# The tail of a graph layer with a routed mixture of experts, its last routing, expert groups and takes in another order

## The chip, the cores and the metric

The kernel runs as one program on one core of one Trainium2 chip. The metric is device time in microseconds (us) of one execution, the median of three. The core has TensorE (PE) with its weight loads (PEld), VectorE (DVE), ScalarE (ACT), GpSimd (POOL) and SyncE (SP). SP, ACT and POOL issue DMAs. Engines run their own instructions in program order and wait for each other on semaphores, so an instruction that waits holds all behind it on its engine.

## The reference, cut to what matters

12500 nodes with 256 features, 212500 edges sorted by destination.

```python
def layernorm(x): return (x - mean(x)) / sqrt(var(x) + 1e-5)

# graph layer
HW = layernorm(x) @ gnn_W
x = x + segment_sum(edge_weight[:, None] * HW[dst], src, 12500) + gnn_b

# mixture of 8 experts, 2 for each node
xn = layernorm_ffn(layernorm(x)) * gamma + beta
logits = xn @ Wr + br
top_vals, top_idx = top_k(logits, 2)
w_full = one_hot(top_idx) * softmax(top_vals)
for e in range(8):
    h = gelu(xn @ W1[e] + b1[e])          # 256 -> 512, exact gelu
    y += (h @ W2[e] + b2[e]) * w_full[..., e]
x = x + y
```

## The kernel before, in words

The first 530 us sort the edges into lists, one for each tile of 128 nodes, and compute `features` (HW). The rest is a software pipeline over 98 tiles, which go in 49 pairs.

**Gathers and sums.** For each tile POOL issues 19 indirect DMAs, each of 128 rows of `features` (`gather_tile`, L586). DVE builds one-hot matrices with the edge weights (`onehots`, L894), and PE sums a tile by 19 products (`sum_tile`, L1392, semaphore `s_agg`). `residual_sum` (L905) and `norms` (L914 to L934, two rounds of statistics, with a square root on ACT in each, `stds`, L1199) make the tokens of the pair. PE transposes them (`transpose_tokens`, L1403), ACT copies them (`move_tokT`, L1206), PE makes the router's product (`router`, L1412), DVE adds the bias (`scores`, L939).

**Routing.** The pairs are cut into seven parts of 6, 8, 8, 8, 7, 7 and 5 pairs, numbered 0 to 6. When a part's logits are there, `route` on DVE picks two experts for each node (L980 to L991), waits for an exponential on ACT (`weigh`, L1250) to make the two weights (L1000 to L1002), makes a histogram (L1009 to L1012), waits for PE's prefix sums over it (`count`, L1467 and L1468), and works out each token's slot and each group's expert (L1016 to L1037, semaphore `s_routed`). Only then can POOL send the part's tokens to `expert_in` (`send_pairs`, L598; four instructions for each pair, 20 for the last part).

**Expert groups.** A group is 256 slots that all belong to one expert; there are 147, and 130 to 146 belong to the last part. For each group SP loads its rows and its b2 (`load_group`, L421 and L425: the rows wait until the group two before has been transposed, the b2 until the one two before has been used). PE transposes (`expert_T`, L1282), DVE copies (`move_xT`, L947), PE multiplies by W1 (`expert_up`, L1442), ACT does the gelu (L1230) and copies the next weights (L1220), PE multiplies by W2 (`expert_down`, L1455), DVE adds b2 (`add_b2`, L955), and ACT stores the result (`store_y`, L1236). `experts(g)` on PE is T(g), down(g - 1), up(g); on DVE it is the copy for g and the add for g - 1.

**Takes and finals.** For each pair POOL fetches its four sets of expert rows (`take`, L627, four instructions; they go through a ring of `YR` = 9 pairs, so pair j waits for the final of pair j - 9). The first take of a part waits until all groups of the part are stored. SP loads the pair's residual (`load_final`, L450, ring of 12), DVE adds the weighted rows (`final`, L1049, 1.75 us for a pair), SP stores the result (`store_final`, L460).

**The tail.** The order is written out by hand. Pair steps 0 to 48 mix sums with up to four expert groups; in step 48 these are groups 117 to 120, two of them ahead of the sum of tile 97 on PE and two behind it. The 26 groups 121 to 146 are left for the tail. The constants `TOKENS_AT`, `ROUTER_AT` and `COUNT_AT` say behind which tail group PE does the last pair's transposes, router product and prefix sums. On DVE `route` calls `beside` in five places, and each call does one more group with the finals that `finals_by` allots to it (three for two groups). `TAKES_FIRST` = 12 pairs are taken ahead of the last part's sends. SP loads the residuals of 12 pairs behind the loads of groups 121 and 122.

Of the kernel before, what the change touches and what calls it, by code (L numbers as in the profile page):

```python
# [9 lines left out]
ALU = mybir.AluOpType  # L10
# [36 lines left out]
def ceil_div(a, b):  # L47
    return -(-a // b)
# [28 lines left out]
def gnn_moe(nc, x, src, dst, edge_weight, gnn_W, gnn_b, gamma, beta, Wr, br, W1, b1_cols, W2, b2, out):  # L77
# [3 lines left out]
    NE, _, H = W1.shape  # L81
# [4 lines left out]
    TILES = ceil_div(N, P)  # L86
# [47 lines left out]
    for p in range(PAIRS):  # L134
# [5 lines left out]
        g += m  # L140
    TAIL_GROUPS = list(range(g, GROUPS))
    RING, YR, OR = 11, 9, 12
# [9 lines left out]
    with ctx:  # L152
# [156 lines left out]
        LAST_PAIR = PAIRS - 1  # L309
        T0G, TAILS = TAIL_GROUPS[0], len(TAIL_GROUPS)  # L310
        TOKENS_AT, ROUTER_AT, COUNT_AT, ROUTED_AT = 1, 2, 5, 6
        TAKES_FIRST = 12

        def finals_by(n):

            return min(max(0, min((3 * n - 1) // 2, TAKES_FIRST), (3 * n - 6) // 2), PARTS[-2][0])

        def halves(groups):
            k = ceil_div(len(groups), 2)
            return groups[:k], groups[k:]  # L320
# [21 lines left out]
        def _(sp):  # L342
# [144 lines left out]
            for g in TAIL_GROUPS[:2]:  # L487
                load_group(g)
            sp.wait_ge(s_agg, TILES)
            for j in range(OR):  # L490
                load_final(j)
            store_residual(LAST_PAIR)
            STORED = 4

            def finish_pairs(a, b):
                for j in range(a, b):
                    store_final(j)
                    if OR <= j + OR - STORED < PAIRS:
                        load_final(j + OR - STORED)
            for n in range(TAILS):  # L500
                finish_pairs(finals_by(n), finals_by(n + 1))
                if n + 2 < TAILS:
                    load_group(TAIL_GROUPS[n + 2])
# [148 lines left out]
        def _(dve):  # L652
# [309 lines left out]

            def route(part, beside=lambda: None):

# [33 lines left out]
                dve.wait_ge(s_exp, part + 1)  # L998
                g1, g2 = gate[:, 0, t0:t0 + nt], gate[:, 1, t0:t0 + nt]
                step(v.tensor_scalar(m1[:, 0:nt], m2[:, 0:nt], 1.0, None, ALU.add))  # L1000
                step(v.reciprocal(g1, m1[:, 0:nt]))
                step(v.tensor_tensor(g2, m2[:, 0:nt], g1, ALU.mult))  # L1002


                ww = kt + 1
                rd = rdata.rearrange("p e t -> p (e t)")[:, 0:NE * ww]
                rr, rc_ = rreset[:, 0:NE * ww], rcum.rearrange("p e t -> p (e t)")[:, 0:NE * ww]
                rd3, rr3, rc3 = (z.rearrange("p (e t) -> p e t", e=NE) for z in (rd, rr, rc_))
# [4 lines left out]
                dve.sem_inc(s_rhist, 1)  # L1013
                dve.wait_ge(s_rprefix, part + 1)
                first_, end_ = rsmall[:, 1, :], rsmall[:, 2, :]
# [21 lines left out]
                step(v.tensor_copy(group_ids[0:1, G0[part]:G0[part] + ng], gf))  # L1037
                dve.sem_inc(s_routed, 1)

            def final(j):  # L1040
# [16 lines left out]
            for p in range(PAIRS):  # L1057
# [13 lines left out]
                for i, (_, b) in enumerate(PARTS):  # L1071
                    if b == p:
                        route(i)
                if p < LAST_PAIR:
# [3 lines left out]

            left = iter(range(TAILS))

            def beside():

                n = next(left)
# [5 lines left out]
            beside()  # L1089
            norms(LAST_PAIR)  # L1090
            for _ in range(1, ROUTER_AT):
                beside()
            scores(LAST_PAIR)
            route(len(PARTS) - 1, beside)
            for _ in range(TAILS - ROUTED_AT):
                beside()
            add_b2(GROUPS - 1)
# [5 lines left out]
        def _(act):  # L1103
# [148 lines left out]
            for p in range(PAIRS):  # L1252
# [9 lines left out]
                for g in after_:  # L1262
                    experts(g)
            experts(T0G)
            stds(LAST_PAIR)
            for n in range(1, TOKENS_AT):
                experts(TAIL_GROUPS[n])
            move_tokT(LAST_PAIR)
            for n in range(TOKENS_AT, COUNT_AT - 1):
                experts(TAIL_GROUPS[n])  # L1270
            weigh(len(PARTS) - 1)
            for n in range(COUNT_AT - 1, TAILS):
                experts(TAIL_GROUPS[n])
            store_y(GROUPS - 1)
# [3 lines left out]
        def _(pe):  # L1278
# [191 lines left out]
            for p in range(PAIRS):  # L1470
# [14 lines left out]
                for g in after_:  # L1485
                    experts(g)
            for n, g in enumerate(TAIL_GROUPS):
                experts(g)
                if n + 1 == TOKENS_AT:
                    transpose_tokens(LAST_PAIR)  # L1490
                if n + 1 == ROUTER_AT:
                    router(LAST_PAIR)
                if n + 1 == COUNT_AT:
                    count(len(PARTS) - 1)
            expert_down(GROUPS - 1)
# [27 lines left out]
```

## Time and profile before

| | us |
|---|---|
| median of 3 runs | 3438.13 |
| lowest and highest | 3436.27, 3444.58 |
| the profiled execution | 3438.56 |
| its span, first to last instruction | 3436.7 |
| busy: PE, DVE, ACT, POOL | 2540.7, 1713.5, 781.2, 2336.9 |
| last gather of edge features ends | 3112.7 |
| sum of tile 97 starts, ends | 3121.9, 3130.1 |
| last part's sends start | 3216.2 |

Rows of a timeline give start and duration in us, the engine and line, the operation, the tensors written and read, and how many instructions of the kind follow each other; in square brackets stands how long the engine had been idle ahead of them and what ended that. An L with a number is a line of the kernel before. POOL's DMA instructions count as busy while it works out their descriptors, not while the bytes move.

### The profile page before, as it was taken

Reading aid. Unit: us, or ns where it says so; the run is one execution under the profiler, and the core shown is the slowest. Engines: PE = TensorE matmul, PEld = TensorE weight load, DVE = VectorE, ACT = ScalarE, POOL = GpSimd, SP = SyncE. Lnnn points to the kernel's source line nnn. Section 1 sums busy time; section 2 is a strip of 40 time slices with the busy share of each in tenths; the row PEclk is TensorE's granted clock in tenths of the full one; section 3 lists DMA queues with packets and bytes.
Section 4 is the critical chain, followed back from the end, with each engine's and each line's share of the span. In section 5 each row is a group of like instructions: output and inputs, shape, how many; then the busy total and the mean of one; then the engine's idle time right before and its main releaser. Section 6 shows DMA issues by size and latency. Waiting matters only on the chain.

```text
span 3436.7 us, 43551 instructions
## 1 busy us (share of the span) xinstructions
PE 2540.7 (74%) x13562; PEld 2187.5 (64%) x13562; DVE 1713.5 (50%) x4625; ACT 781.2 (23%) x1728; POOL 2336.9 (68%) x2396
## 2 busy tenths in 40 slices
PE   5888862545458776689866898679886888598894
PEld 5777762434357665578655777568775777487773
DVE  9999993343334343344443444434452444333444
ACT  3444420000012121122211222122221222123231
POOL 2333336777777777777777777777777777776477
PEclk8999986767689888899978999889998998899997
DMA  4555504444345443455534555445554555456687
GB/s 139 177 173 176 173 19 121 139 142 143 109 138 163 139 147 124 143 163 156 163 128 138 162 161 160 133 143 170 163 153 137 164 148 157 132 170 190 184 278 240
DMA packets 355716, 529.14 MB, mean 154 GB/s; under 512 B 65547, under 2 KB 279201, under 8 KB 355537
## 3 DMA queue, kind: packets, MB, share of 16 engines
q0 software_dynamic: 112288, 299.43, 29.0%
q1 hardware_dynamic: 190515, 176.17, 16.7%
q10 hardware_dynamic: 52734, 51.35, 4.5%
q8 instruction: 89, 1.46, 0.2%
q14 instruction: 90, 0.74, 0.1%
HBM read 379.43 MB, written 147.30 MB: 153 GB/s over the span
## 4 chain that ended last, share of the span: by engine, by line
POOL 56%; issue 25%; DVE 9%; PE 8%; DMA 1%; ACT 0%; ACTq 0%; SPq 0%; DVEq 0%; POOLq 0%
POOL U L586 49%; POOL expert_in L598 6%; PE ps L1455 3%; PE ps L1442 3%; DVE U L790 2%; DVE U L782 1%; PE ps L1392 1%; POOL U L627 1%; DVE small L733 1%; DMA U<-expert_in 1%; DVE U L700 1%; DVE U L1049 0%; DVE U L752 0%; DVE U L788 0%; DVE U L757 0%
## 5 line engine op out<-in xcount | busy, mean ns | idle before, releaser
L586 POOL DMA_INDIRECT U<-features,U x1862 | 1789.5, 961 | 573.1 <-issue 566.4
L1392 PE MATMUL ps<-U 128*128 128x256 f32 x3724 | 957.7, 423 | 630.2 <-DMA U<-features,U 630.0
L1392 PEld LDWEIGHTS ps<-U 128*128 128x128 f32 x3724 | 796.6, 216 | 779.6 <-DMA U<-features,U 649.2
L1455 PE MATMUL ps<-U 128*128 x2352 | 541.9, 384 | 21.6 <-ACT U L1230 16.8
L1442 PE MATMUL ps<-U 128*128 128x256 f32 x2352 | 534.4, 380 | 17.6 <-DVE U L947 15.7
L894 DVE TENSOR_SCALAR U<-iota_row,U 128x128 f32<-128x128 f32 x1862 | 487.9, 360 | 25.2 <-PE ps L1392 24.1
L1442 PEld LDWEIGHTS ps<-U 128*128 128x128 f32 x2352 | 447.2, 190 | 82.4 <-DVE U L947 21.8
L1455 PEld LDWEIGHTS ps<-U 128*128 128x128 f32 x2352 | 438.2, 191 | 90.6 <-issue 36.4
L1230 ACT ACTIVATE U<-ps,U 128x256 f32<-128x256 f32 x588 | 241.3, 471 | 947.6 <-PE ps L1442 947.0
L947 DVE COPY U<-ps 128x512 f32<-128x512 f32 x147 | 101.5, 690 | 620.8 <-PE ps L1282 616.6
L539 POOL DMA_INDIRECT edge_lists<-U,list_at x128 | 164.9, 1289 | 357.4 <-issue 215.4
L955 DVE TENSOR_TENSOR U<-ps,U 128x512 f32<-128x512 f32 x147 | 101.5, 690 | 416.4 <-PE ps L1455 416.4
L598 POOL DMA_INDIRECT expert_in<-U,slot x196 | 191.3, 976 | 87.4 <-issue 59.4
L627 POOL DMA_INDIRECT U<-expert_out,slot x196 | 189.5, 967 | 74.8 <-issue 58.8
L1307 PE MATMUL ps<-U 128*98 128x162 bf16 x1664 | 160.7, 256 | 84.5 <-DVE U L790 75.0
L1307 PEld LDWEIGHTS ps<-U 128*98 128x98 bf16 x1664 | 149.3, 141 | 98.9 <-issue 95.0
L1206 ACT ACTIVATE U<-ps 128x512 f32<-128x512 f32 x49 | 29.3, 597 | 644.2 <-PE ps L1282 644.2
L1282 PE MATMUL ps<-ident,U 128*128 128x128 f32 (+1 forms) x984 | 150.5, 283 | 27.4 <-DVE U L934 16.9
L1220 ACT ACTIVATE U<-U 128x1024 f32 x147 | 156.0, 1061 | 7.1 <-issue 6.0
L1282 PEld LDWEIGHTS ps<-ident,U 128*128 128x128 f32 (+1 forms) x984 | 120.0, 148 | 46.3 <-DVE U L934 20.9
L1297 PE MATMUL ps<-U 128*128 128x312 bf16 (+11 forms) x1536 | 138.4, 239 | 0.0
L1230 ACT ACT_TABLE_LOAD x48 | 61.6, 1283 | 331.1 <-PE ps L1442 331.1
(150 smaller groups left out, 1915.7 us busy)
## 6 DMA issues: line engine op xcount, KB each, us to landing
expert_in<-zeros SPq DMA_DIRECT2D x74, 512.0 KB, 6.0
U<-expert_in SPq DMA_DIRECT2D x147, 256.0 KB, 4.0
expert_out<-U ACTq DMA_DIRECT2D x147, 256.0 KB, 3.1
U<-features,U POOLq DMA_INDIRECT x1862
U<-in_b SPq DMA_DIRECT2D x147, 128.0 KB, 3.7
residual<-U SPq DMA_DIRECT2D x49, 256.0 KB, 3.8
U<-residual SPq DMA_DIRECT2D x49, 256.0 KB, 5.3
U<-in_x SPq DMA_DIRECT2D x25, 500.0 KB
```

The lines of the kernel that those rows point to most:

```text
L539: q.indirect_dma_start(out=edge_lists, out_offset=bass.IndirectOffsetOnAxis(ap=list_at[b][0:TILES, 0:1], axis=0), in_=listed[b][0:TILES, : ...
L586: q.indirect_dma_start(out=gathered[:, s * CPT + c, :], out_offset=None, in_=features[:, :], in_offset=bass.IndirectOffsetOnAxis(ap=src_ro ...
L598: q.indirect_dma_start(out=expert_in[:, :], out_offset=bass.IndirectOffsetOnAxis(ap=slot[0:n, 2 * j + t, k:k + 1], axis=0), in_=tok_ring[0 ...
L627: q.indirect_dma_start(out=y_ring[r][0:n, 2 * t + k, :], out_offset=None, in_=expert_out[0:G0[part_of(j) + 1] * GT, :], in_offset=bass.Ind ...
L894: last = v.tensor_scalar(onehot_w[:, s * CPT + c, :], iota_row[:, :], row_f[:, u:u + 1], edge_wf[:, u:u + 1], ALU.is_equal, ALU.mult)
L1220: a.activation(W1g.rearrange("p k h -> p (k h)"), W1_all[:, bass.ds(e * (KD * H), KD * H)], ACT.Copy).then_inc(s_w1, 1)
L1230: a.activation(hT[:, k, :], ps[:, HB + k // 2, GT * (k % 2):GT * (k % 2) + GT], ACT.Gelu, bias=b1_all[:, bass.ds(e * KH + k, 1)]).then_inc ...
L1282: return nc.tensor.transpose(out_, in_, ident[0:n, 0:n])
L1307: last = mm(ps[0:TILES, 4 + s % 2, 0:2 * MW], oh[par][:, s * BC + c, :], M_bf[:, s * BC + c, :], start=(c == 0), stop=(c == BC - 1))
L1392: last = mm(ps[:, AGG + s, 0:D], onehot_w[:, s * CPT + c, :], gathered[:, s * CPT + c, :], start=(c == 0), stop=(c == CPT - 1))
L1442: last = mm(ps[:, HB + k // 2, GT * (k % 2):GT * (k % 2) + GT], W1g[:, j, k * P:(k + 1) * P], xT[:, j, :], start=(j == 0), stop=(j == KD - 1))
L1455: last = mm(ps[:, YB, j * D:(j + 1) * D], hT[:, k, j * P:(j + 1) * P], W2_all[:, bass.ds(e * (KH * D) + k * D, D)], start=(k == 0), stop=( ...
```

## The change

The computation is the same, and every engine executes the same work. Only its order changes, from pair step 48 on.

- Two groups, 119 and 120, leave step 48 for the tail list, which then has 28 groups. In step 48 PE does group 117, the sum of tile 97, and group 118.
- In the tail PE's order is written out: group 119; T(120); token transposes; down(119); router product; up(120); T(121); prefix sums (`count`); down(120); up(121); then groups 122 to 146.
- DVE does the residual sum, the copy for 119, the norms, the add for 118, the copy for 120, the add for 119, the scores; then `choose` (the picking and the histogram of `route`), the copy for 121, `place` (slots and groups), the add for 120, and `gates` (the two weights). Finals begin at group 122.
- ACT's exponential comes behind group 120.
- POOL takes 6 pairs ahead of the last sends.
- SP loads residuals of 6 pairs, group 121, stores the last residual, loads group 122, and loads six more residuals.
- `finals_by` allots two finals to each of groups 122 to 124, none to the next two, and then 13 for 8 groups.

```diff
-    TAIL_GROUPS = list(range(g, GROUPS))
+    TAIL_GROUPS = STEP_GROUPS[-1][2:] + list(range(g, GROUPS))
+    STEP_GROUPS[-1] = STEP_GROUPS[-1][:2]
...
-        TOKENS_AT, ROUTER_AT, COUNT_AT, ROUTED_AT = 1, 2, 5, 6
-        TAKES_FIRST = 12
+        TAKES_FIRST = 6
...
-            return min(max(0, min((3 * n - 1) // 2, TAKES_FIRST), (3 * n - 6) // 2), PARTS[-2][0])
+            return min(max(0, min(2 * (n - 3), TAKES_FIRST)) + max(0, (n - 7) * 13 // 8), PARTS[-2][0])
...
 # SP
-            sp.wait_ge(s_agg, TILES)
-            for j in range(OR):
-                load_final(j)
-            store_residual(LAST_PAIR)
...
+            sp.wait_ge(s_agg, TILES)
+            for j in range(OR // 2):
+                load_final(j)
+            load_group(TAIL_GROUPS[2])
+            store_residual(LAST_PAIR)
+            load_group(TAIL_GROUPS[3])
+            for j in range(OR // 2, OR):
+                load_final(j)
...
 # DVE
-            residual_sum(LAST_PAIR)
-            beside()
-            norms(LAST_PAIR)
-            for _ in range(1, ROUTER_AT):
-                beside()
-            scores(LAST_PAIR)
-            route(len(PARTS) - 1, beside)
-            for _ in range(TAILS - ROUTED_AT):
-                beside()
+            last = len(PARTS) - 1
+            residual_sum(LAST_PAIR)
+            move_xT(TAIL_GROUPS[0])
+            norms(LAST_PAIR)
+            add_b2(TAIL_GROUPS[0] - 1)
+            move_xT(TAIL_GROUPS[1])
+            add_b2(TAIL_GROUPS[0])
+            scores(LAST_PAIR)
+            choose(last)
+            move_xT(TAIL_GROUPS[2])
+            place(last)
+            add_b2(TAIL_GROUPS[1])
+            gates(last)
+            assert finals_by(3) == 0
+            for n in range(3, TAILS):
+                experts(TAIL_GROUPS[n])
+                for j in range(finals_by(n), finals_by(n + 1)):
+                    final(j)
...
 # PE
-            for n, g in enumerate(TAIL_GROUPS):
+            experts(TAIL_GROUPS[0])
+            expert_T(TAIL_GROUPS[1])
+            transpose_tokens(LAST_PAIR)
+            expert_down(TAIL_GROUPS[0])
+            router(LAST_PAIR)
+            expert_up(TAIL_GROUPS[1])
+            expert_T(TAIL_GROUPS[2])
+            count(len(PARTS) - 1)
+            expert_down(TAIL_GROUPS[1])
+            expert_up(TAIL_GROUPS[2])
+            for g in TAIL_GROUPS[3:]:
                 experts(g)
```

The same change as the built programs have it, at three places. Lines of the changed kernel are its own. First POOL, from the last gathers (`features`) over the first takes (`expert_out`) and the last part's sends (`expert_in`) to the end, before:

```order
L586 DMA U<-features,U 128x256 x114
L627 DMA U<-expert_out,slot 128x256 x48
L598 DMA expert_in<-U,slot 37888x256 x20
L627 DMA U<-expert_out,slot 128x256 x146
L627 DMA U<-expert_out,slot 84x256 x2
```

and now:

```order
L590 DMA U<-features,U 128x256 x114
L631 DMA U<-expert_out,slot 128x256 x24
L602 DMA expert_in<-U,slot 37888x256 x20
L631 DMA U<-expert_out,slot 128x256 x170
L631 DMA U<-expert_out,slot 84x256 x2
```

24 take instructions have moved behind the 20 sends.

Second SP, from the load of group 120 on, before and with the loads of groups 121 and 122 between (L421 loads a group's rows, L425 its b2, L450 a pair's residual, L442 stores the last residual, L460 stores a result):

```order
L417 TENSOR_LOAD group_ids
L417 ISA x2
L421 DMA U<-expert_in 128x2x256
L425 ISA
L425 DMA U<-in_b 128x256
L450 DMA U<-residual 128x2x256 x12
L442 DMA residual<-U 128x2x256
L460 DMA out<-U 128x2x256
```

and now, where the first row is the b2 of group 120 and the group loads are those of 121 and 122:

```order
L425 DMA U<-in_b 128x256
L450 DMA U<-residual 128x2x256 x6
L417 TENSOR_LOAD group_ids
L417 ISA x2
L421 DMA U<-expert_in 128x2x256
L425 ISA
L425 DMA U<-in_b 128x256
L442 DMA residual<-U 128x2x256
L417 TENSOR_LOAD group_ids
L417 ISA x2
L421 DMA U<-expert_in 128x2x256
```

The load of group 121 stood ahead of all residual loads and stands behind six of them; the other six follow behind group 122.

Third PE, round the prefix sums of the last part (over `rsmall`), with the semaphores that each row waits for; before, between up(124) and T(125):

```order
L1442 MATMUL ps<-U 128x256 x7
L1467 MATMUL ps<-rsmall,lower 128x8 [waits s_rhist]
L1468 MATMUL ps<-rsmall,ones 128x8
L1424 TENSOR_LOAD group_ids
L1424 ISA x2
L1282 MATMUL ps<-ident,U 128x128 [waits s_xT,s_ld10]
```

and now, between T(121) and down(120):

```order
L1457 MATMUL ps<-U 128x256 x7
L1439 TENSOR_LOAD group_ids
L1439 ISA x2
L1297 MATMUL ps<-ident,U 128x128 [waits s_xT,s_ld11]
L1297 MATMUL ps<-ident,U 128x128 x3
L1482 MATMUL ps<-rsmall,lower 128x8 [waits s_rhist]
L1483 MATMUL ps<-rsmall,ones 128x8
L1470 ISA [waits s_y,s_h]
```

The prefix sums have moved ahead by four groups less a transpose, and now stand behind a T that waits for its load (`s_ld11`).

## Rows read from the trace of the kernel before

**Rows 1.** The page: busy time by engine; the chain that ended last, by engine.

```profile
PE 2540.7 (74%) x13562; PEld 2187.5 (64%) x13562; DVE 1713.5 (50%) x4625; ACT 781.2 (23%) x1728; POOL 2336.9 (68%) x2396
...
POOL 56%; issue 25%; DVE 9%; PE 8%; DMA 1%; ACT 0%; ACTq 0%; SPq 0%; DVEq 0%; POOLq 0%
```

**Rows 2.** Waits from 3112 to 3437 us: total, times, longest.

```profile
POOL expert_in L598 <- DVEq L1038: 28.0, 1, 28.0
...
POOL U L627 <- DVE U L1049: 13.2, 2, 9.3
...
PE ps L1282 <- DMA U<-expert_in: 9.0, 6, 7.2
```

**Rows 3.** Timeline of POOL: first take, 25th take, first send, and takes behind.

```profile
3112.98 0.95 POOL L627 DMA_INDIRECT U<-expert_out,slot  x1 [0.30 <-issue]
...
3142.99 0.95 POOL L627 DMA_INDIRECT U<-expert_out,slot  x1 [0.30 <-issue]
...
3216.19 1.00 POOL L598 DMA_INDIRECT expert_in<-U,slot  x1 [27.98 <-DVEq L1038]
...
3241.98 0.98 POOL L627 DMA_INDIRECT U<-expert_out,slot  x1 [0.30 <-issue]
...
3405.13 1.01 POOL L627 DMA_INDIRECT U<-expert_out,slot  x1 [0.30 <-issue]
...
3429.47 0.96 POOL L627 DMA_INDIRECT U<-expert_out,slot  x1 [0.31 <-issue]
```

**Rows 4.** PE: timeline, and a stretch: us, busy, granted clock, DMA share, GB/s.

```profile
3114.08 0.63 PE L1282 MATMUL ps<-ident,U 128*128 128x128 f32 x4
...
3121.86 8.37 PE L1392 MATMUL ps<-U 128*128 128x256 f32 x38
...
3166.28 1.97 PE L1282 MATMUL ps<-ident,U 128*128 128x128 f32 x8 [12.11 <-DVE U L934]
...
3203.83 0.59 PE L1467 MATMUL ps<-rsmall,lower 128*128 128x8 f32 x2 [3.02 <-DVEq L1013]
...
3247.26 1.12 PE L1282 MATMUL ps<-ident,U 128*128 128x128 f32 x4 [7.17 <-DMA U<-expert_in]
...
3257.77 3.72 PE L1455 MATMUL ps<-U 128*128 x16 [0.69 <-ACT U L1230]
...
3256.48:3381.04 124.56, 115.25 (x542) 1.00 0.87 271
```

**Rows 5.** Stretches of DVE: choose (four pieces, sum), place (two, sum), norms.

```profile
sum 4.89, DVE 4.16; mean DVE 1.04
...
sum 4.11, DVE 3.63; mean DVE 1.82
...
3159.07:3166.25 7.18, 6.15 (x18) 0.50 1.07 364
```

**Rows 6.** Timeline of ACT: a table load for the square root; the last store.

```profile
3156.18 1.28 ACT L1199 ACT_TABLE_LOAD   x1
...
3395.11 0.37 ACTq L1236 DMA_DIRECT2D expert_out<-U  x1
```

**Rows 7.** SP: timeline; then landings of sends, group loads and stores, 3112 to 3437.

```profile
3152.07 8.76 SPq L450 DMA_DIRECT2D U<-residual  x12
...
3166.65 0.47 SPq L460 DMA_DIRECT2D out<-U  x1
3167.95 0.37 SPq L421 DMA_DIRECT2D U<-expert_in  x1
...
DMA to landing us min/median/max: 2.4/2.4/5.6
...
DMA to landing us min/median/max: 3.1/4.6/6.1
...
DMA to landing us min/median/max: 2.2/4.5/7.6
```

More of the change, by code:

```diff
@@ L309, in gnn_moe @@
         LAST_PAIR = PAIRS - 1
-        T0G, TAILS = TAIL_GROUPS[0], len(TAIL_GROUPS)
-        TOKENS_AT, ROUTER_AT, COUNT_AT, ROUTED_AT = 1, 2, 5, 6
-        TAKES_FIRST = 12
+        TAILS = len(TAIL_GROUPS)
+        TAKES_FIRST = 6
         def finals_by(n):
-            return min(max(0, min((3 * n - 1) // 2, TAKES_FIRST), (3 * n - 6) // 2), PARTS[-2][0])
+            return min(max(0, min(2 * (n - 3), TAKES_FIRST)) + max(0, (n - 7) * 13 // 8), PARTS[-2][0])
         def halves(groups):
-            k = ceil_div(len(groups), 2)
+            k = min(2, ceil_div(len(groups), 2))
             return groups[:k], groups[k:]
@@ L499, in finish_pairs @@
                         load_final(j + OR - STORED)
+            sp.wait_ge(s_agg, TILES)
[6 more added lines that the diff above has]
+                load_final(j)
             for n in range(TAILS):
                 finish_pairs(finals_by(n), finals_by(n + 1))
-                if n + 2 < TAILS:
+                if 4 <= n + 2 < TAILS:
                     load_group(TAIL_GROUPS[n + 2])
@@ L961, in experts, with prefix_views, choose @@
                     add_b2(g - 1)
-            def route(part, beside=lambda: None):
+            def prefix_views(kt):
+                ww = kt + 1
+                rd = rdata.rearrange("p e t -> p (e t)")[:, 0:NE * ww]
+                rr, rc_ = rreset[:, 0:NE * ww], rcum.rearrange("p e t -> p (e t)")[:, 0:NE * ww]
+                rd3, rc3 = (z.rearrange("p (e t) -> p e t", e=NE) for z in (rd, rc_))
+                return rd3, rr, rd, rc_, rc3, ww
+            def choose(part):
                 a, b = PARTS[part]
@@ L997, in route @@
                         step(v.tensor_scalar(z, z, real_row[:, 0:1], None, ALU.mult))
[L998 to L1008, printed above, removed]
+                rd3, rr, rd, rc_, rc3, ww = prefix_views(kt)
+                rr3 = rr.rearrange("p (e t) -> p e t", e=NE)
                 step(v.tensor_copy(rd3[:, :, 1:ww], oh12[:, 0:kt, :].rearrange("p t e -> p e t")))
@@ L1013, in route, with place @@
                 dve.sem_inc(s_rhist, 1)
+            def place(part):
+                a, b = PARTS[part]
+                t0, nt = 2 * a, 2 * (b - a)
+                kt = 2 * nt
+                rd3, rr, rd, rc_, rc3, ww = prefix_views(kt)
                 dve.wait_ge(s_rprefix, part + 1)
@@ L1038, in route, with gates @@
                 dve.sem_inc(s_routed, 1)
+            def gates(part):
+                a, b = PARTS[part]
+                t0, nt = 2 * a, 2 * (b - a)
+                dve.wait_ge(s_exp, part + 1)
+                g1, g2 = gate[:, 0, t0:t0 + nt], gate[:, 1, t0:t0 + nt]
+                step(v.tensor_scalar(m1[:, 0:nt], m2[:, 0:nt], 1.0, None, ALU.add))
+                step(v.reciprocal(g1, m1[:, 0:nt]))
+                step(v.tensor_tensor(g2, m2[:, 0:nt], g1, ALU.mult))
             def final(j):
@@ L1072, in _ @@
                     if b == p:
-                        route(i)
+                        choose(i)
+                        place(i)
+                        gates(i)
                 if p < LAST_PAIR:
@@ L1077, in _ @@
                     experts(g)
-            left = iter(range(TAILS))
-            def beside():
-                n = next(left)
+            last = len(PARTS) - 1
[13 more added lines that the diff above has]
+            for n in range(3, TAILS):
                 experts(TAIL_GROUPS[n])
@@ L1086, in beside @@
                     final(j)
-            residual_sum(LAST_PAIR)
-            beside()
-            norms(LAST_PAIR)
-            for _ in range(1, ROUTER_AT):
-                beside()
-            scores(LAST_PAIR)
-            route(len(PARTS) - 1, beside)
-            for _ in range(TAILS - ROUTED_AT):
-                beside()
             add_b2(GROUPS - 1)
@@ L1263, in _ @@
                     experts(g)
-            experts(T0G)
             stds(LAST_PAIR)
-            for n in range(1, TOKENS_AT):
-                experts(TAIL_GROUPS[n])
+            experts(TAIL_GROUPS[0])
             move_tokT(LAST_PAIR)
-            for n in range(TOKENS_AT, COUNT_AT - 1):
-                experts(TAIL_GROUPS[n])
+            experts(TAIL_GROUPS[1])
             weigh(len(PARTS) - 1)
-            for n in range(COUNT_AT - 1, TAILS):
-                experts(TAIL_GROUPS[n])
+            for g in TAIL_GROUPS[2:]:
+                experts(g)
             store_y(GROUPS - 1)
@@ L1486, in _ @@
                     experts(g)
-            for n, g in enumerate(TAIL_GROUPS):
-                experts(g)
[L1489 to L1494, printed above, removed]
+            experts(TAIL_GROUPS[0])
+            expert_T(TAIL_GROUPS[1])
[8 more added lines that the diff above has]
+            for g in TAIL_GROUPS[3:]:
+                experts(g)
             expert_down(GROUPS - 1)
```

## The prediction, made before the changed kernel was timed

> **What bounds the kernel now.** The page comes first: POOL is busy for 68% of the span and leads the chain that ended last with 56% [rows 1]. Nearly all of that is the gathers of edge features, which the change does not touch. So I read only what follows the last gather, 3112.98 us to 3436.7 us. The waits of POOL in that stretch [rows 2] show two kinds: 28.0 us ahead of the last part's sends, and 13.2 us in which takes wait for a ring slot (for a finished pair on DVE). The timeline of POOL [rows 3] places them. Twelve takes of pairs (48 instructions) run from 3112.98 to about 3188, then POOL stands still until 3216.19, when the routing of part 6 is there. From then to the end there is no gap: 20 sends take 3241.98 - 3216.19 = 25.8 us, 148 takes follow at (3429.47 - 3241.98) / 147 = 1.275 us each, and 31.6 us lie between the start of pair 44's first take (3405.13) and the end. So the end is set by when the routing is ready plus what POOL still has to issue. The rows of PE [rows 4] show the second limit: from the start of group 131 to that of group 146, 15 groups took 124.56 us, 8.304 each, and the takes of pairs 44 to 48 need the output of the last group.
>
> **1. POOL's order: six takes first.** 24 take instructions move from ahead of the sends to behind them, into 24 x 1.275 = 30.6 us that nothing covers. In front, they filled time that was idle anyway, and the 13.2 us of slot waits go, since six pairs fit the ring of nine. After the change the first 24 end at 3143.0 (start of the 25th take, [rows 3]). With routing at the old time the kernel would be 30.6 us slower. It breaks even when the sends start at 3216.2 - 30.6 = 3185.6.
>
> **2. When the routing is ready.** Before, 3130.1 (tile 97 summed: 3121.86 plus 8.2) to 3216.2 is 86.1 us [rows 3, 4]. I follow the new order from the same place; T, down and up with a group's number are its three parts on PE. T starts at 3256.48 and the next down at 3257.77 [rows 4], so T takes 1.3 us, of which 0.45 are work and the rest a wait for the gelu; the other 7.0 us are down and up in equal parts, 16 matmul passes each, 3.5 us.
> - Sum of tile 97: PE is free for it at 3114.1 [rows 4], where it does T(118) before the change. The last gather was issued 1.25 us ahead of 3112.98; with the 2.4 us that sends take to land [rows 7] it is there at 3114.1 to 3115. The sum ends at 3123.2, so 6.9 us earlier.
> - T(118), down(117), up(118), T(119) end at 3123.6, 3127.1, 3130.6 and 3131.0. DVE adds b2 and the residual at 3127.1 to 3128.6 under up(118), copies xT(119) by 3131.8, and does the norms: 7.2 us [rows 5], plus 0.4 because ACT's table load of 1.28 us [rows 6] now barely hides under gelu and weights. Normed at 3139.4. Before, a wait for a residual load and a final stood in the same place.
> - PE meanwhile does down(118) and up(119), and T(120) by 3139.2: it waits 0.3 us for the norms instead of 12.1 us [rows 4]. Token transposes end at 3140.2. ACT copies them behind gelu(119), by 3141.5. down(119) ends at 3143.8, the router's product at 3144.6, DVE's scores (behind one b2) at 3144.9.
> - choose: the same instructions as before took 4.9 us in four pieces [rows 5]. The gate arithmetic is no longer among what waits. Histogram ready at 3149.8. Before, three groups with five finals stood between the pieces.
> - count on PE now stands behind T(121), and T(121) needs its load. SP issues that load late: b2 of group 120 waits for the add after the norms (3140.1), then come six residual loads. Twelve took 8.8 us of issue, so six take 4.4, and 0.8 us lie between a DMA's end and the next group's load [rows 7]: issued at 3146.0. Landing takes 3.1 to 6.1 us, median 4.6 [rows 7]. It comes behind 1.5 MB, so I take 5.0: 3151.0. T(121) ends at 3151.6 and count at 3152.7 (two products of 0.6 us like the one at 3203.83, [rows 4]). The detour costs 1.8 us over the histogram's own time; it costs nothing at the fastest landing of these rows and 2.9 us at the slowest.
> - place: 4.1 us [rows 5], so 3156.8, and 0.3 to POOL's first send: **3157.2**. The softmax's weights stand behind it and take 0.7 us of DVE, which PE hides.
>
> A page of the Trainium skill, DMA: Bandwidth & Descriptors, section Anatomy of one DMA — SWDGE (gpsimd) path, puts a transfer at about 2.0 us plus its bytes over 436 GB/s. That fit is for DMAs that GpSimd issues; applied to these 256 KB loads it is an estimate of 2.6 us, the trace's fastest is 3.1, and by the page the sends would begin 1.8 us earlier. The trace decides here.
>
> **3. The sum on POOL.** POOL idles 3157.2 - 3143.0 = 14.2 us instead of 41.2 (28.0 + 13.2). Sends to 3183.0, then 152 takes of pairs 6 to 43 at 1.275: pair 44 at 3376.8, and 31.6 more is 3408.4. Against 3436.7 that is -28.3, which is also 59.0 (routing earlier) minus 30.6 (more takes behind it), to rounding.
>
> **4. The sum on PE.** down(120) ends at 3156.2, up(121) at 3159.7, and T(122) starts there. The stall of 7.2 us at 3247.26 for the sends [rows 4] goes: the sends land by 3186, and group 130 is due near 3226. T(146) starts 24 x 8.304 = 199.3 later, 3359.0. T(146) started at 3256.48 + 124.56 = 3381.04 before, and from there to the store of its output were 3395.11 - 3381.04 = 14.1 us [rows 4, 6], so 3373.1, and the store lands in 4.5 us (median, [rows 7]): 3377.6. POOL is ready for pair 44 at 3376.8, so PE is the later by 0.8 us: 3377.6 + 31.6 = **3409.2**. Before, the same store landed 5.5 us ahead of need. This is the new balance: both engines end together, so a loss on either counts in full.
>
> Extra losses on PE, not in the sum: T(123) waits for a load that SP issues behind b2(122) (which waits for the add behind place) and six more residual loads, about 3163 + 5 against 3168 wanted, so 0 to 1 us. Groups with two finals put the load of the group after next late; before, PE waits six times for such a load, 9.0 us in all, 7.2 of them the one wait for the sends [rows 2]; the other five hardly show in the 8.30 us per group. The new pattern has 13 pairs to 8 groups instead of 12. I put 0 to 8 us on this, at 0 to 0.5 us for each of the 16 groups and nearest to the low end. Finals do not hold DVE: pair 13, say, is issued by 3183.0 + 8 x 5.1 = 3223.8, and its final stands in the step of group 130, whose T starts at 3226.1, behind 5.7 us of copy and b2 and one other final: 3233.6. Transfers of this size land in under 7.6 us [rows 7]. Nor do finals hold POOL: the slot of pair 13 is free at 3235.4 and wanted by pair 22 at 3183.0 + 16 x 5.1 = 3264.6.
>
> So span 3409.2 + 1 for PE's waits = 3410. The profiled execution took 3438.56 with a span of 3436.7, 1.9 more, and lies 0.4 above the median of the three runs. That gives **3411 us**, 27 us or 0.8% less. About 0.3% (10 us) is what a measurement of this kernel can tell from no change.
>
> **Rivals.**
> - PE loses more than I give it: loads land behind the denser traffic. The DMA engines are already 87% busy in the stretch of groups [rows 4]. If half of the 24 groups slip by 1 us, pair 44 waits for the last store and the time is 3423. For it: PE and POOL now end together, so such a slip is paid in full. Against it: apart from the one for the sends, the present waits for loads are 1.8 us in all, and do not show in the period. Chance 0.2, 3417 to 3428.
> - The routing does not get earlier as planned, since some waits of the new chain are long (T(121) behind its load, ACT's store behind add_b2, SP behind place). At a send start of 3175 to 3185 the kernel gains 0 to 10 us: within 0.3%. Against it: each wait above is bounded by rows. Chance 0.07, 3428 to 3448.
> - Slower, one mechanism: POOL has 24 more instructions behind the routing. Every microsecond by which the sends start after 3185.6 is lost; at the old time, 3216.2, it is 3438 + 31 = 3469. It needs 28 us more than my chain of 34 us (3123.2 to 3157.2), for example a wait that closes round SP, DVE and PE and opens only with a further group. I found none. Chance 0.04.
> - Better than forecast: the load lands in 3.1 us and the last store in 2.2. Then the sends start at 3155.4 and POOL alone sets 3406.6 of span, 3408 in time. The rest of the downside is spread between runs. Chance of a time below 3405: 0.05.
>
> **Numbers.** My case, 3405 to 3417, has 0.64. The range of 8 in 10 takes the case in and reaches well into the first rival: 3405 to 3425. Faster by over 0.3% (under 3428): 0.64 + 0.2 + 0.05 = 0.89. Within 0.3%: 0.07. Slower: 0.04.
>
> **What would show it.** In the changed kernel's profile: the sum of tile 97 starts near 3115; PE's wait of 12.1 us for the norms is under 1 us; POOL waits once, some 14 us, ahead of the sends, which start near 3157; from there it has no gap up to pair 44, and there at most a few us, released by the store of expert outputs; PE keeps 8.3 us per group from group 122 on. Wrong would be: sends after 3165, a period above 8.5 us, or DVE's finals waiting for takes in the group stretch.

## The result, and the profile after

The changed kernel takes 3415.3 us (median of four, 3415.1 to 3422.6); the kernel before, run beside it, took 3436.3 to 3444.6. The ratio is 0.9933, 95% interval 0.9915 to 0.9952, which is 23 us less (16 to 29). The profiled execution has a span of 3413.5 us. The forecast was 3411 us, 27 less.

The span alone hides something. The instructions ahead of pair step 48 are the same in both kernels, and yet the first take, which POOL issues right behind the last gather, starts at 3114.68 us here and at 3112.98 before [rows 3]. In the further kernels below, which have the same instructions there, it starts between 3112.0 and 3120.2. So I compare what comes behind the first take: 323.7 us before, 298.8 us now, 24.9 less. Times with a plus sign count from there.

POOL's timeline: first take, last take ahead of the sends, first send, pair 44's first take (the same rows as [rows 3] has of before).

```profile
3114.68 0.95 POOL L631 DMA_INDIRECT U<-expert_out,slot  x1 [0.30 <-issue]
...
3143.85 0.95 POOL L631 DMA_INDIRECT U<-expert_out,slot  x1 [0.30 <-issue]
...
3159.67 1.00 POOL L602 DMA_INDIRECT expert_in<-U,slot  x1 [14.87 <-DVEq L1044]
...
3380.80 0.96 POOL L631 DMA_INDIRECT U<-expert_out,slot  x1 [2.89 <-DMA expert_out<-U]
```

POOL waits 14.9 us for the routing instead of 28.0, and no longer for ring slots. The first send stands at +45.0 instead of +103.2. Then comes the new thing: 2.9 us ahead of pair 44, released by the store of the last group's output. Waits after: total, times, longest (compare [rows 2]):

```profile
POOL expert_in L602 <- DVEq L1044: 14.9, 1, 14.9
...
PE ps L1297 <- DMA U<-expert_in: 6.4, 7, 2.3
...
POOL U L631 <- DMA expert_out<-U: 3.5, 3, 2.9
```

PE's timeline from the sum of tile 97 to T(123) (compare [rows 4]; L1297 is a transpose, L1470 down, L1457 up, L1482 the prefix sums):

```profile
3117.81 8.47 PE L1407 MATMUL ps<-U 128*128 128x256 f32 x38 [1.89 <-DMA U<-features,U]
...
3141.77 1.15 PE L1297 MATMUL ps<-ident,U 128*128 128x128 f32 x8
...
3153.68 0.86 PE L1297 MATMUL ps<-ident,U 128*128 128x128 f32 x4 [2.27 <-DMA U<-expert_in]
3154.34 0.43 PE L1482 MATMUL ps<-rsmall,lower 128*128 128x8 f32 x2
...
3155.04 4.86 PE L1470 MATMUL ps<-U 128*128 x16
3159.74 3.62 PE L1457 MATMUL ps<-U 128*128 128x256 f32 x16
3163.19 0.60 PE L1297 MATMUL ps<-ident,U 128*128 128x128 f32 x4
...
3173.41 0.66 PE L1297 MATMUL ps<-ident,U 128*128 128x128 f32 x4 [1.48 <-DMA U<-expert_in]
```

The sum starts at +3.1 instead of +8.9. The token transposes follow T(120) almost without a gap (8 in one row at 3141.77) where PE waited 12.1 us before. T(121) waits 2.3 us for its rows. The down behind it takes 4.86 us where the others take 3.6 to 3.7: the granted clock was lower. Two stretches of PE: length, busy, clock, DMA share and GB/s.

```profile
3151.00:3155.00 4.00, 1.73 (x10) 0.87 0.99 333
3155.00:3160.00 5.00, 5.00 (x19) 0.76 0.04 11
```

SP's timeline with the load of group 121 behind six residuals, then of group 123 behind six more, and how long group loads took to land (compare [rows 7]):

```profile
3143.43 3.67 SPq L450 DMA_DIRECT2D U<-residual  x6
3147.70 0.37 SPq L421 DMA_DIRECT2D U<-expert_in  x1
...
3165.77 0.37 SPq L421 DMA_DIRECT2D U<-expert_in  x1
...
DMA to landing us min/median/max: 3.6/5.3/7.6
```

### The profile page after: what moved, and what is told of

Same layout as the page of the kernel before. It is cut to its first block, busy times and chain, and to the rows that moved or that the text cites. A ratio compares the mean times of both kernels' runs of the same rounds, so it can differ in the third digit from the quotient of the medians.

```text
span 3413.5 us, 43556 instructions
## 1 busy us (share of the span) xinstructions
PE 2535.5 (74%) x13562; PEld 2184.5 (64%) x13562; DVE 1711.6 (50%) x4625; ACT 781.5 (23%) x1728; POOL 2333.5 (68%) x2396
## 3 DMA queue, kind: packets, MB, share of 16 engines
q1 hardware_dynamic: 190515, 176.17, 16.4%
## 4 chain that ended last, share of the span: by engine, by line
POOL 55%; issue 25%; DVE 9%; PE 8%; DMA 2%; SPq 0%; ACTq 0%; ACT 0%; DVEq 0%; POOLq 0%
POOL U L590 50%; POOL expert_in L602 5%; PE ps L1470 3%; PE ps L1457 3%; DVE U L794 2%; DVE U L786 1%; PE ps L1407 1%; DMA U<-expert_in 1%; DVE small L737 1%; DVE U L704 1%; DVE U L756 1%; DVE U L792 0%; DVE U L761 0%; POOL U L631 0%; DVE U L1065 0%
## 5 line engine op out<-in xcount | busy, mean ns | idle before, releaser
L1470 PE MATMUL ps<-U 128*128 x2352 | 539.3, 382 | 23.3 <-ACT U L1248 18.8
L1457 PE MATMUL ps<-U 128*128 128x256 f32 x2352 | 532.3, 379 | 9.1 <-DVE U L951 7.4
L1470 PEld LDWEIGHTS ps<-U 128*128 128x128 f32 x2352 | 436.0, 190 | 91.4 <-issue 37.9
L1457 PEld LDWEIGHTS ps<-U 128*128 128x128 f32 x2352 | 446.3, 190 | 71.8 <-DVE U L951 11.4
L1297 PE MATMUL ps<-ident,U 128*128 128x128 f32 (+1 forms) x984 | 148.4, 281 | 9.2 <-DMA U<-expert_in 6.4
L943 DVE TENSOR_TENSOR logits<-ps,br_row 128x16 f32<-128x16 f32 x49 | 8.6, 175 | 260.7 <-PE ps L1427 260.6
L1297 PEld LDWEIGHTS ps<-ident,U 128*128 128x128 f32 (+1 forms) x984 | 119.4, 148 | 26.7 <-DMA U<-expert_in 10.2
```

The lines of the kernel that those rows point to most:

```text
L1297: return nc.tensor.transpose(out_, in_, ident[0:n, 0:n])
L1457: last = mm(ps[:, HB + k // 2, GT * (k % 2):GT * (k % 2) + GT], W1g[:, j, k * P:(k + 1) * P], xT[:, j, :], start=(j == 0), stop=(j == KD - 1))
L1470: last = mm(ps[:, YB, j * D:(j + 1) * D], hT[:, k, j * P:(j + 1) * P], W2_all[:, bass.ds(e * (KH * D) + k * D, D)], start=(k == 0), stop=( ...
```

## The experiments

The theory: behind the first take the time is the later of two ends. One is POOL's queue (first send plus 20 sends and the takes behind). The other is PE's last group, whose store pair 44 needs, plus 20 takes. The rival that most runs test is that one of them alone sets the time. The columns up to "end" are of each profiled run, in us from its first take; "waited there" is POOL's wait for the last store at pair 44. The ratio is of the timed executions:

| kernel | first send | pair 44 | waited there | end | ratio to before, 95% interval |
|---|---|---|---|---|---|
| before | +103.2 | +292.2 | 0 | +323.7 | 1 |
| changed | +45.0 | +266.1 | 2.9 | +298.8 | 0.9933 (0.9915 to 0.9952) |
| before, six takes first (e1) | +97.5 | +315.8 | 0 | +348.3 | 1.0076 (1.0059 to 1.0093) |
| before, sum earlier (e2) | +91.6 | +283.6 | 4.5 | +315.3 | 0.9969 (0.9957 to 0.9982) |
| changed, 8 takes first (e3) | +46.8 | +270.0 | 14.9 | +302.2 | 0.9935 (0.9918 to 0.9951) |
| changed, 12 takes first (e4) | +74.0 | +267.5 | 6.0 | +299.1 | 0.9933 (0.9917 to 0.9950) |
| changed, two loads earlier (e5) | +43.9 | +268.1 | 5.2 | +300.9 | 0.9929 (0.9913 to 0.9946) |
| changed, gates first (e6) | +48.0 | +273.8 | 7.7 | +306.8 | 0.9938 (0.9921 to 0.9954) |
| changed, down in quarters (e7) | +46.3 | +266.4 | 0 | +298.8 | 0.9914 (0.9897 to 0.9930) |
| e3 + e5 + e7 (e8) | +44.8 | +265.2 | 10.2 | +297.4 | 0.9894 (0.9878 to 0.9911) |
| changed, split loads (e9) | +44.8 | +265.8 | 3.0 | +298.7 | 0.9927 (0.9910 to 0.9943) |
| all relieved (e10) | +49.4 | +254.7 | 0 | +286.8 | 0.9887 (0.9871 to 0.9904) |
| PE's side relieved (e11) | +45.9 | +266.9 | 0 | +299.7 | 0.9927 (0.9911 to 0.9944) |
| POOL's side relieved (e12) | +47.7 | +269.3 | 18.5 | +301.0 | 0.9932 (0.9915 to 0.9949) |

e1 to e4 ran on one chip, e5 to e8 on a second and e9 to e12 on a third, each beside the kernel before, so ratios can be compared everywhere and times only within a chip. An interval reaches some 6 us to either side: the ratios from 0.9927 to 0.9938 can't be told apart, and e7's 0.9914 is not clear of the changed kernel's either.

### Six takes first, alone

```diff
 # kernel before
-        TAKES_FIRST = 12
+        TAKES_FIRST = 6
```

> The kernel before with one number changed: six pairs are taken ahead of the last sends instead of twelve, nothing else. Theory (POOL's queue behind the routing sets the end of this kernel): the sends start 103 us after the last gather as before, POOL now stands idle ahead of them for 73 us instead of 41, and 24 takes of 1.275 us run behind them, so the time from the last gather to the end goes from 323.7 to 354 us, and the kernel is 30 us slower (ratio 1.009). Rival (the takes fit anywhere, since POOL has idle time and the expert groups set the end): within 5 us of the kernel before.

Measured: 1.0076, 26 us slower. The profile shows POOL idle 65.8 us in one piece:

```profile
POOL expert_in L598 <- DVEq L1038: 65.8, 1, 65.8
```

The end moved by 24.6 us and the first send by -5.7; from the send to the end it took 250.8 us instead of 220.5, 30.3 more for 24 takes. The price of a take was right, and a first send that came 5.7 us sooner, which I had not expected, took a fifth of it back. Most of that comes from the edit itself: `finals_by` reads `TAKES_FIRST` too, so six finals and not eight stand on DVE ahead of the end of the last routing. DVE's timeline of the kernel before has three finals in these steps:

```profile
3198.00 3.49 DVE L1049 SCALAR_TENSOR_TENSOR U<-U,gate 128x256 f32<-128x256 f32 x8
...
3212.38 1.79 DVE L1049 SCALAR_TENSOR_TENSOR U<-U,gate 128x256 f32<-128x256 f32 x4
```

In e1 the first row is one final of 1.79 us and the second is not there. The two finals that are gone are 3.4 us. A lead of 1.0 us was there already ahead of them, and the rest are waits of DVE for PE that got shorter. This part of the change is a loss by itself.

### The sum of tile 97 earlier, alone

```diff
 # kernel before
-    TAIL_GROUPS = list(range(g, GROUPS))
+    TAIL_GROUPS = STEP_GROUPS[-1][2:] + list(range(g, GROUPS))
+    STEP_GROUPS[-1] = STEP_GROUPS[-1][:2]
...
```

> The kernel before with only the regrouping of the change: groups 119 and 120 go from the last pair step to the tail list, so that the sum of tile 97 comes one group earlier on PE; the routing stays spread over the tail groups and twelve pairs are taken first. Theory: the sum starts some 6 us earlier (it started 8.9 us after the last gather before and 3.1 us in the changed kernel), everything up to the sends moves with it, and the kernel gains 6 us (from the last gather to the end 318 us instead of 323.7). Rival (the routing waits for group work that has not moved): 0 us.

Measured: 0.9969, 11 us faster; 8.4 in the profile. The sum starts 6.0 us earlier (+2.9), as said, but the first send comes 11.6 us earlier, twice what I expected: in the kernel before, the steps of groups 119, 120 and 121 stand between the sum of tile 97 and the norms, here only those of 118 and 119, so a whole group's time is saved as well (the token transposes start at +40.1 instead of +53.3). And POOL does not get all of it:

```profile
POOL expert_in L599 <- DVEq L1039: 28.5, 1, 28.5
...
POOL U L628 <- DMA expert_out<-U: 4.5, 1, 4.5
```

A wait at pair 44 appears at once. So the kernel before was within a few us of the second limit, as its 5.5 us of slack said.

### How many takes first, in the changed kernel

```diff
 # changed kernel (finals_by keeps its 6)
-        TAKES_FIRST = 6
+        TAKES_FIRST = 8
```

> The changed kernel with eight pairs taken first instead of six (the schedule of the finals kept). Theory (PE's last group is the later of two ends that nearly meet): POOL's wait ahead of the sends falls from 14.9 to 5 us, its wait ahead of pair 44 rises from 2.9 to some 13 us, and the time stays (0 to -1 us). Rival (POOL's queue alone sets the end, as in the kernel before): 10 us faster.

```diff
 # changed kernel (finals_by keeps its 6)
-        TAKES_FIRST = 6
+        TAKES_FIRST = 12
```

> The changed kernel with twelve pairs taken first as in the kernel before (the schedule of the finals kept). Takes of pairs 9 to 11 now wait for the finals of pairs 0 to 2, so the sends start only some 70 us after the last gather instead of 45, but 24 fewer takes stand behind them. Theory: POOL reaches pair 44 259 us after the last gather, ahead of the last group's store at 266, group 130 finds its rows in time, and the time stays within 1 us of the changed kernel. Rival (what counts is when the routing lets the sends start): up to 25 us slower. Rival (POOL's queue alone sets the end): 4 to 6 us faster.

With eight, POOL's wait moved whole from one place to the other, with twelve it moved to the ring slots and to pair 44 (first fence eight, second twelve):

```profile
POOL U L631 <- DMA expert_out<-U: 14.9, 1, 14.9
POOL expert_in L602 <- DVEq L1044: 6.8, 1, 6.8
```

```profile
POOL U L631 <- DVE U L1065: 14.9, 4, 13.9
POOL U L631 <- DMA expert_out<-U: 6.3, 2, 6.0
```

Both are as fast as the changed kernel (0.9935, 0.9933). With twelve, the sends start 29 us later and the end does not move. So for the change as it stands, no gain or loss from the number of takes ahead of the sends can be seen between 6 and 12; the theory holds and both one-sided rivals fall.

In its profile e3 ends 3.4 us later than the changed kernel, since T(146) starts 4.3 us later (+253.5). Part of that begins at T(121). In all four runs with eight or more takes first and the load of group 121 behind six residuals (e3, e4, e10, e12) T(121) started 7.2 to 8.4 us after its load was issued and had waited 3.0 to 5.0 us; in the five with six takes first (changed, e6, e7, e9, e11) it was 5.7 to 6.1 and 1.9 to 2.3. More takes first are thus not quite free for PE.

### SP's order

```diff
 # changed kernel, SP
+            load_group(TAIL_GROUPS[2])
             sp.wait_ge(s_agg, TILES)
             for j in range(OR // 2):
                 load_final(j)
-            load_group(TAIL_GROUPS[2])
             store_residual(LAST_PAIR)
             load_group(TAIL_GROUPS[3])
+            load_group(TAIL_GROUPS[4])
...
```

> The changed kernel with another order on SP alone: the rows of group 121 are loaded ahead of the first six residuals, and those of group 123 ahead of the other six. Theory: T(121) no longer waits 2.3 us for its load and T(123) no longer 1.5 us, the down behind them no longer runs slow; the sends start 1.2 us earlier and the last group's store comes 3 to 5 us earlier, so the kernel gains 3 us (POOL then waits little or nothing at pair 44). Rival (the wait at those places is for traffic as a whole, so it moves to the next load): 0 to 1 us.

T(121) no longer waited, and the first send came 1.1 us earlier, as said. The end did not gain (+300.9, where 3 us less than the changed kernel's +298.8 was expected). PE's timeline, at T(124) and its down:

```profile
3187.22 0.66 PE L1298 MATMUL ps<-ident,U 128*128 128x128 f32 x4 [3.73 <-DMA U<-expert_in]
3187.71 5.31 PE L1471 MATMUL ps<-U 128*128 x16
```

The wait moved to the next load behind the six residuals, grew to 3.7 us and again left a slow down. The rival's number held. Whether it is the place on SP or the traffic that makes a load late, a second order asks (the code is shortened):

```diff
 # changed kernel, SP, from group 123 on
+            load_group(TAIL_GROUPS[4], "x")
             for n in range(3, TAILS):
-                finish_pairs(finals_by(n), finals_by(n + 1))
-                load_group(TAIL_GROUPS[n + 2])
+                load_group(TAIL_GROUPS[n + 2], "x")   # rows
+                load_group(TAIL_GROUPS[n + 1], "b")   # b2
+                finish_pairs(finals_by(n), finals_by(n + 1))
```

> The changed kernel with another order on SP in the tail from group 123 on: the rows of the group after next are loaded ahead of the finals' stores and residual loads of a step, its b2 one step later; nothing else. Theory (PE's small waits for group rows come from their place on SP, behind the finals): from group 124 on no group waits for its rows, the last store comes about 3 us earlier, the wait of 2.9 us at pair 44 shrinks to under 1, and the time from the last gather to the end goes from 298.8 to 296 us, where POOL's queue binds. Rival (the traffic of the DMA engines makes the loads late wherever they stand): 298 to 301 us.

From group 124 on no T waited any more; T(146) started at +248.6 instead of +249.2, and the end stayed (+298.7). The theory was right on the cause of the waits, their place on SP, and wrong on their price, 3 us: 0.85 us of a T's 1.3 are a wait for the gelu anyway, and the small waits for rows had hidden in it.

### The weights of the softmax

```diff
 # changed kernel: gates() again ahead of the histogram, last part alone
+                if b == PAIRS:
+                    gates(part)
                 rd3, rr, rd, rc_, rc3, ww = prefix_views(kt)
...
-            gates(last)
```

> The changed kernel with the weights of the softmax again ahead of the histogram, for the last part alone, as in the kernel before. Theory: DVE then waits for ACT's exponential, which comes behind group 120's gelu and the next weights (ends 2.0 us behind the start of the histogram) and 0.7 us of arithmetic, so histogram, prefix sums and sends come 2 to 4 us later; PE's down(120) stands behind the prefix sums, so the last store comes as much later too: 2 to 4 us slower. Rival (both have slack): 0 us.

The first arithmetic of the weights waits 3.3 us on DVE, the prefix sums 2.7 us on PE, and the down behind them is slow (first fence DVE, second PE):

```profile
3157.32 0.17 DVE L1054 TENSOR_SCALAR m<-m 128x10 f32<-128x10 f32 x1 [3.34 <-ACT m L1269]
```

```profile
3159.21 0.60 PE L1483 MATMUL ps<-rsmall,lower 128*128 128x8 f32 x2 [2.73 <-DVEq L1015]
...
3160.09 5.68 PE L1471 MATMUL ps<-U 128*128 x16
```

The first send is 3.0 us later, in the range. The end is 7.9 us later in the profile, because PE's last store is: T(122) starts 3.9 us later, and from there to T(146) it took 204.6 us instead of 200.7, with three waits for rows of 1.8 to 2.4 us, which the edit doesn't explain. The timed ratio (0.9938) puts it 3 us behind e5 of the same chip, inside both intervals. So: a cost of 3 us on the routing is shown, one of 3 to 8 on the whole is likely and not settled.

### Both sides

```diff
 # changed kernel, PE's product with W2
-                pe.wait_ge(s_h, g * KH + KH)
                 for j in range(2):
                     for k in range(KH):
+                        if j == 0:
+                            pe.wait_ge(s_h, g * KH + k + 1)
```

> The changed kernel, where PE's product with W2 waits for each quarter of the gelu at the pass that reads it, and no longer for all four quarters ahead of the first. Theory (PE's groups and POOL's queue end together): a group falls from 8.30 us to 7.6 or 7.7, the wait of 2.9 us at pair 44 goes, and then POOL's queue is the bound: 3 us faster, not 16. Rival (PE alone sets the end): 25 groups by 0.6 us, 15 us faster. Rival (the gelu's last quarter is late all the same): 0 us.

The run with both sides relieved, e8, has the edits of e3, e5 and e7 together.

> The changed kernel with three edits that relieve both ends: eight pairs taken first, the loads of groups 121 and 123 ahead of residuals, and the product with W2 waiting for quarters of the gelu. Theory (the two ends bind together, so that relief pays only when both get it): POOL's queue is 10 us shorter behind the sends and the last store 15 to 20 us earlier, so the kernel gains 11 to 13 us on the changed one, while each edit alone gives 0 to 3. Rival (another limit stands close behind, the traffic of the DMA engines or finals that wait for takes): 3 to 6 us.

e7: the wait at pair 44 is gone, the end is +298.8 all the same, since the first send came 1.3 us later (the sum of tile 97 took 10.2 us instead of 8.5, at a lower granted clock); POOL's queue binds. An undisturbed group took 7.35 us, but the mean was 8.19 (the changed kernel's is 8.36) and not the 7.6 or 7.7 of the expectation: twelve T's waited 16.4 us in all for their rows. e8: +297.4, with 10.2 us of waiting at pair 44. Here ten T's waited 18.2 us:

```profile
PEld ps L1298 <- DMA U<-expert_in: 22.2, 10, 4.4
PE ps L1298 <- DMA U<-expert_in: 18.2, 10, 4.0
```

With the gelu's gap gone nothing hides these waits any more. By its profile e8 gains 1.4 us on the changed kernel, inside neither the theory's 11 to 13 nor the rival's 3 to 6. But this is the slowest of its four executions (3403.5 to 3416.6 us), and the timed ratio, 0.9894, is some 13 us under the changed kernel's. So e8 alone leaves the question open. The last three runs ask it again on one chip, beside e9. They combine: nine takes first (POOL's side), the quarters with three finals for two groups (PE's side), and the split loads in all three.

```diff
 # changed kernel + split loads of e9; e10 all of it, e11 without the first, e12 without the others
-        TAKES_FIRST = 6
+        TAKES_FIRST = 9
...
-            ... max(0, (n - 7) * 13 // 8) ...
+            ... max(0, (n - 7) * 3 // 2) ...
...
+ the wait for quarters of the gelu (e7)
```

> The changed kernel with four edits: nine pairs taken first, three finals for two groups from group 126 on, the product with W2 waiting for quarters of the gelu, and the rows of the group after next loaded ahead of the finals. Theory (the two ends bind together, and the late rows were what kept the quarters from paying in the run with both sides relieved): a group takes 7.4 to 7.6 us, POOL hardly waits for the routing, and from the last gather to the end it takes 282 to 287 us instead of 298.8, 12 to 16 us faster than the changed kernel. Rival (traffic is the next limit): 293 us or more.

> As the run with all relieved, but with six pairs taken first as in the changed kernel, so that only PE's side is relieved. Theory: PE's last store lands 15 us or more ahead of need, POOL does not wait at pair 44, and POOL's queue (252 us from the first send) sets the end: 296 to 298 us from the last gather, 1 to 3 us faster than the changed kernel. Rival (PE alone sets the end): as fast as the run with all relieved.

> The changed kernel with nine pairs taken first and the rows of the group after next loaded ahead of the finals, but the product with W2 as it was. Theory: POOL's queue would end 15 us earlier, but a group still takes 8.3 us, so POOL waits 10 to 14 us at pair 44 and the time from the last gather to the end is 295 to 298 us. Rival (POOL's queue alone sets the end): 283 us.

PE's side alone +299.7, POOL's side alone +301.0, both +286.8: 12 us for the two together and nothing for either. The medians say the same: 3414.1 us for e9, which has neither, 3415.3 (e11), 3415.1 (e12) and 3401.4 (e10). In size, two expectations missed: e11 ended 2 us above its 296 to 298 (the first send came 0.9 us later than in the changed kernel, and POOL took 253.8 us from there, not 252), and e12 3 us above its 295 to 298, with 18.5 us at pair 44 where 10 to 14 were expected, since PE's groups began 4.0 us later than in e9. The waits of POOL in e12 and of e10:

```profile
POOL U L643 <- DMA expert_out<-U: 18.5, 1, 18.5
```

```profile
POOL expert_in L614 <- DVEq L1056: 4.2, 1, 4.2
...
POOL U L643 <- DMA expert_out<-U: 0.3, 1, 0.3
```

and a group in e10, T to T 7.34 us, with the down right behind the T:

```profile
3265.56 0.60 PE L1309 MATMUL ps<-ident,U 128*128 128x128 f32 x4
3265.99 3.62 PE L1483 MATMUL ps<-U 128*128 x16
3269.45 3.62 PE L1469 MATMUL ps<-U 128*128 128x256 f32 x16
3272.90 0.60 PE L1309 MATMUL ps<-ident,U 128*128 128x128 f32 x4
```

What the split loads are worth shows in PE's time from T(122) to T(146): 200.7 us in the changed kernel, 200.1 with the split loads alone (e9), 196.5 with the quarters alone (e7), 179.4 with both (e11, which also has the other schedule of finals). Neither of the two waits is worth much while the other stands.

e10 has the lowest ratio of the study, 0.9887 of the kernel before (0.9871 to 0.9904), 14 us under PE's or POOL's side alone on the same chip; e8's 0.9894 can't be told from it. Its POOL queue is now the bound again. The first send comes at +49.4, 4.7 us later than in e9: the sum of tile 97 took 10.8 us instead of 8.5, and T(121) waited 5.0 us behind the residual loads, so part of what is left lies there.

## Why the prediction was right

Step by step, counted from the first take:

| step | forecast | measured |
|---|---|---|
| sum of tile 97 starts | +2.0 | +3.1 |
| tokens of the last pair done | +26.4 | +27.5 |
| histogram ready | +36.8 | +38.2 |
| load of group 121 issued, landed | +33.0, +38.0 | +33.0, +39.0 |
| first send | +44.2 | +45.0 |
| T(122) starts | +46.7 | +48.5 |
| T(146) starts | +246.0 | +249.2 |
| pair 44's first take | +264.6 | +266.1 |
| end | +297.2 | +298.8 |

- **POOL's order.** 30.6 us for 24 takes behind the sends: e1 gives 30.3 from send to end.
- **The routing earlier.** 59.0 us forecast, 58.2 measured. Two small terms were sized a little low. PE started the sum 3.1 us after the first take, not 2.0: the 2.4 us taken for a landing is the median over all sends of the run, and the 20 sends of this stretch had 3.5. The load of group 121 took 5.9 us to land, not 5.0. Some luck was in it: the sum took 8.5 us, near the 8.2 assumed, but in seven of the later runs 10.2 to 10.9.
- **Two ends that meet.** PE was said to be the later by 0.8 us (1.8 with its extra waits). POOL waited 2.9. e3, e4, e10, e11 and e12 show the meeting itself. That PE's lateness came out so close is in part an offset: T(146) started 3.2 us after its forecast, and the last store then landed in 2.6 us where 4.5 were taken.
- **The term that was mis-sized** is PE between T(121) and T(123). I had the wait of T(121), but not the slower clock behind it (the down took 4.86 us against 3.5 assumed), and 0 to 1 us for T(123) was 1.5. From T(122) to T(146) it took 200.7 us, 1.4 over the 199.3 taken from before; the 1 us put on for late loads covers most of that. e9 shows that without the late loads behind T(123) the end is the same. A second term, from pair 44's first take to the end, was 32.7 us and not the 31.6 of before; no run says why.
- **The rest of the difference**, 1.7 of the 3.3 us by which the span missed its forecast, lies ahead of the first take, in instructions that did not change.
- **Rivals.** The one with PE losing more happened in a small way: PE waited for late rows, 6.4 us in seven waits, but e9 puts those from group 124 on down to the place of the loads on SP and not to traffic alone, and the end was 1.6 us over the forecast and not 12. The slower one did not happen; e1 prices it. The claim that finals hold neither DVE nor POOL stood: the sum of POOL's waits for finals in the changed kernel is 1.2 us in four times, none over 0.3, and no final waits for a take before +275, behind the last group.
- One thing the prediction left out: the end would hardly have moved with twelve takes first. "Six takes first" was costed at 30.6 us lost and bought back by the routing; in fact, with the new routing it costs and brings nothing that can be seen (e4), since PE's end hides it.

## What to carry to other kernels

Where a queue on one engine and the work of another end within a few us of each other, price a change against both and look at the first instruction that needs both; relief of one side alone reads as no effect, and two such edits were worth 12 us together here. Ask of every small wait what it hides in: taking away the waits for rows gave 0.6 us while PE waited 0.85 us a group for the gelu, and some 17 us once that gap was closed (e7 against e11, with another schedule of finals). A product over pieces can wait piece by piece for the engine that makes them. And look who else reads a constant before calling an edit of it one change.

## What the runs showed of the hardware

- A stop of PE can cost more than its length. The sum of tile 97 is the same 38 products in every run. Behind stops of 1.4 to 1.9 us (changed, e3, e5, e6, e9) it took 8.5 us at a granted clock of 1.00; behind stops of 2.1 to 4.6 us (e2, e4, e7, e8, e10, e11, e12) it took 10.2 to 10.9 us at 0.77 to 0.83, a mix of the two levels, 2.4 GHz and 1.2 GHz.
- In the same way a down took 4.86 us (changed kernel), 5.31 (e5) and 5.68 (e6, where two stops came close together) instead of 3.7, with a granted clock of 0.76 in the changed kernel's stretch. Ahead of it PE had been idle for 2.27 us and then done only small products. The length of a stop alone does not decide it: behind stops of 2.41 us (e6) and 2.47 (e11) a T and then a down of 3.6 us followed, behind 2.35 us (e7) a down of 5.3.
- 256 KB loads that stood behind six others of the same size landed in 5.9 and 7.6 us (changed kernel); the median of group loads went from 4.6 us [rows 7] to 5.3, while the traffic in the stretch of groups rose only from 271 to 277 GB/s.
- The same first 3100 us, the same instructions, put the first take at times that differ by up to 8 us between profiled runs, also on one chip (3112.0 in e7, 3120.2 in e5). A change that acts in the last tenth is better read from its own stretch than from the span.
